# Row-tile attention layers: scores issued between two rounds of transposes, copies exchanged between VectorE and ScalarE, a second context buffer, and weights of the last layer folded during layer 2

## What was changed

1. In `step` of the row tiles TensorE issues the scores of tile k+3 between rounds 0 and 1 of tile k's transposes, and not after round 1 and the last product of tile k-1.
2. VectorE copies out the `ct` and `kt` items, ScalarE the `v` items; before, it was the other way round. ScalarE's first item (`v` or `zt`) comes after its copy of round 2, and no longer before the exponent.
3. The context of layer 0 and the transposed context of layer 1 have two buffers each, in turn, and SyncE's loads are unrolled by two.
4. The weights of layer 3 are no longer loaded and folded between layers 2 and 3: in each batch of layer 2 three 128x128 blocks are loaded, transposed at the end of the batch and multiplied in the first step of the next, two heads a batch.

```diff
@@ buffers
+        SPARE = RING * NK + 2 * CH * PAIR
+        NATS = [NAT[:, :, :], flat[0:CK, SPARE:SPARE + CH * D].rearrange("p (c d) -> p c d", c=CH)]
+        CTS = {0: [CT[:, :], CT[:, :]], 1: [CT[:, :], flat[:, SPARE:SPARE + NK]]}
-        wo3 = sb("wo3", [128, PAIRS, D])
...
@@ sync: layer 0 and the weights of layer 3
+            context(0, NATS[0], "nat_in00")
...
+            context(1, NATS[1], "nat_in01")
+            save(0)
+            with sp.Fori(0, NB // 2 - 1) as i:
+                for par in (1, 0):
+                    b = 2 * i + (2 - par)
+                    stand(sp, S("nat_used0"), b + PRIME)
+                    context(b + 1, NATS[1 - par], f"nat_in0{1 - par}")
+                    save(b)
+            save(NB - 1)
...
+            def weights3(b):
+                stand(sp, S("w3_turned"), b + PRIME)
+                sp.dma_start(W3r[:, 0, :], A["L3_xattn_Wq"][:, bass.ds(b * D, D)]).then_inc(S("w3_in"), 16)
+                sp.dma_start(W3r[:, 1:3, :], A["L3_xattn_Wkv"].rearrange("p (a n) -> p a n", a=2)
+                             [:, :, bass.ds(b * D, D)]).then_inc(S("w3_in"), 16)
+                stand(sp, S("w3_folded"), b + PRIME)
+                sp.dma_start(W3o, A["L3_xattn_Wo"][bass.ds(b * D, D), :]).then_inc(S("w3o_in"), 16)
@@ tensor: rows_pe, step
                     turn(i, k, 0)
+                    if not (isinstance(g, int) and g + ahead_of >= TILES_B * NB):
+                        scores(i, k + ahead_of)
                     turn(i, k, 1)
                     if not first:
                         gather(i, k - 1, 2)
-                    if not (isinstance(g, int) and g + ahead_of >= TILES_B * NB):
-                        scores(i, k + ahead_of)
                     item(i, k, 0)
                     turn(i, k, 2)
@@ tensor: top_pe (layer 2)
+                def turn_weights(b):
...
+                    for a in range(3):
+                        mm = pe.transpose(PS[:, 3, a * D:(a + 1) * D], W3r[:, a, :], ident[:, :])
+                    mm.then_inc(S("w3_turned"), 1)
+                def fold_weights(b):
...
+                    for a in range(2):
+                        of = slice(a * DH3, (a + 1) * DH3)
+                        pe.matmul(PS[:, 3, a * D:(a + 1) * D], W3T[of, 0, :], W3T[of, 1, :], start=True, stop=True)
+                        pe.matmul(PS[:, 3, (2 + a) * D:(3 + a) * D], W3T[of, 2, :], W3o[of, :],
+                                  start=True, stop=True).then_inc(S(("w3_half", "w3_folded")[a]), 1)
...
                     weigh(i, k)
+                    if j == 0 and not (isinstance(b, int) and b == 0):
+                        fold_weights(b - 1)
                     if j in (1, 2, 3) and not (isinstance(b, int) and b == NB - 1):
                         keys(i, k // NT + 1, j - 1)
+                    if j == NT - 1:
+                        turn_weights(b)
@@ tensor: between layers 2 and 3
-            pe.wait_ge(S("w_l3"), 32)
-            for i in range(24):
...
-                pe.transpose(PS[:, i % 4, 0:128], W3r[:, i * 128:(i + 1) * 128], ident[:, :])\
-                  .then_inc(S("w3t_ps"), 1)
-            for h in range(NH):
...
-            pe.wait_ge(S("gm_ready"), 2 * NH)
@@ scalar: rows_act
-                    if what and what[0] in ("ct", "kt", "zt"):
+                    if what and what[0] in ("v", "zt"):
                         evacuate(PS[:, 3, :], b + 1, (k // TILES_B + 1) % 2, what, items.number(b, what))
...
-                    item(i, k, 0)
                     if not (isinstance(g, int) and g + 2 >= TILES_B * NB):
                         exps(i, k + 2)
                     columns(i, k, 2)
+                    item(i, k, 0)
                     item(i, k, 1)
@@ scalar: top_act (layer 2)
+                def folded_out(b):
+                    act.wait_ge(S("w3_folded"), b + 1 + PRIME)
+                    act.activation(G3[:, bass.ds(2 * b, 2), :], PS[:, 3, 0:2 * D], ACT.Copy)
+                    act.activation(M3[:, bass.ds(2 * b, 2), :], PS[:, 3, 2 * D:4 * D], ACT.Copy)\
+                       .then_inc(S("w3_saved"), 1)
...
+                    if j == NT - 1:
+                        act.wait_ge(S("w3_turned"), b + 1 + PRIME)
+                        act.activation(W3T[:, :, :], PS[:, 3, 0:3 * D], ACT.Copy).then_inc(S("w3_out"), 1)
@@ vector: rows_dve, evacuate and item
+                    if kind == "ct":
+                        dve.tensor_copy(CT[:, at], PS[:, 3, 0:500]).then_inc(S(f"prep_out{layer}"), 1)
...
+                    elif layer == 0:
+                        dve.tensor_scalar(KTT[:, par, at], PS[:, 3, 0:500], colat[f"bk{n}"], None, ALU.add)\
                            .then_inc(S(f"prep_out{layer}"), 1)
                     else:
-                        add(b - 2, number)
+                        dve.tensor_copy(KTT[:, par, at], PS[:, 3, 0:500]).then_inc(S(f"prep_out{layer}"), 1)
...
-                    if what and what[0] in ("v", "y"):
+                    if what and what[0] in ("ct", "kt"):
                         evacuate(b + 1, (k // TILES_B + 1) % 2, what, items.number(b, what))
+                    elif what and what[0] == "y":
+                        add(b - 1, items.number(b, what))
```

More of the change, by code:

```diff
@@ L297, in megakernel @@
         VN = VV[0:CK, 0, 0:CH * NH * HW].rearrange("p (c h w) -> p c h w", c=CH, h=NH)
[L298 to L302, removed]
-        wo3 = sb("wo3", [128, PAIRS, D])
+        M3 = big[:, 7168:9216].rearrange("p (h d) -> p h d", h=NH)
+        Q3 = big[:, 0:7168].rearrange("p (h t) -> p h t", h=NH)
+        G3 = big[:, 4864:6912].rearrange("p (h d) -> p h d", h=NH)
+        W3AT = 5 * NK + 2 * CH * 128
+        W3r = flat[:, W3AT:W3AT + 3 * D].rearrange("p (a n) -> p a n", a=3)
+        W3T = flat[:, W3AT + 3 * D:W3AT + 6 * D].rearrange("p (a n) -> p a n", a=3)
+        W3o = flat[:, W3AT + 6 * D:W3AT + 7 * D]
         LT = sb("LT", [D, T])
@@ L369, in _ @@
                 sp.dma_start(dst[0][:, :], A[f"L0_xattn_{name}"]).then_inc(S("w_l0_matrices"), 16)
[L370 to L396, removed]
@@ new lines, in context, with save, transposed @@
+            def context(b, into, signal):
+                sp.dma_start(into, A["ctx_1024"][bass.ds(b, 1), :, :].rearrange(
+                    "a (p c) d -> p (a c) d", c=CH)).then_inc(S(signal), 16)
+            def save(b):
+                stand(sp, S("ct_made"), b + 1)
+                sp.dma_start(scratch[bass.ds(b, 1), :, :].rearrange("a p n -> p (a n)"),
+                             CT[:, :]).then_inc(S("ct_saved"), 16)
+            def transposed(b, into, signal):
+                sp.dma_start(into, scratch[bass.ds(b, 1), :, :].rearrange(
+                    "a p n -> p (a n)")).then_inc(S(signal), 16)
@@ new lines, in _ @@
+            context(0, NATS[0], "nat_in00")
+            sp.wait_ge(S("w_raw"), 16 * len(RAWS))
+            sp.wait_ge(S("mask_made"), 1)
+            sp.wait_ge(S("tw_ready"), len(RAWS))
+            context(1, NATS[1], "nat_in01")
[6 more added lines that the diff above has]
+                    save(b)
@@ new lines, in _ @@
+            save(NB - 1)
+            sp.wait_ge(S("ct_saved"), 16 * NB + 16)
+            sp.wait_ge(S("ct_used0"), NB)
+            sp.wait_ge(S("nat_used0"), NB + PRIME)
+            transposed(0, CTS[1][0], "ct_in10")
+            transposed(1, CTS[1][1], "ct_in11")
+            with sp.Fori(0, NB // 2 - 1) as i:
+                for par in (0, 1):
+                    b = 2 * i + par + 2
+                    stand(sp, S("ct_used1"), b - 1)
+                    transposed(b, CTS[1][par], f"ct_in1{par}")
@@ new lines, in _ @@
+            sp.wait_ge(S("ct_used1"), NB)
+            sp.wait_ge(S("moe_done"), 1)
+            with sp.Fori(0, NB) as b:
+                stand(sp, S("nat_used2"), b + PRIME)
+                context(b, NAT[:, :, :], "nat_in2")
+                stand(sp, S("k_ps2"), 3 * b + PRIME)
+                transposed(b, CT[:, :], "ct_in2")
+                weights3(b)
+            sp.wait_ge(S("nat_used2"), NB + PRIME)
+            with sp.Fori(0, NB) as b:
+                stand(sp, S("v3_ready"), 4 * b + PRIME)
+                stand(sp, S("xt_made"), b + PRIME)
+                context(b, NAT[:, :, :], "nat_in3")
@@ L411, in link @@
                 pool.wait_ge(S("pool_step"), n[0])
-            for name in ("nat_used0", "nat_used2", "v3_ready", "xt_made", "ct_used1", "k_ps2", "scores_out",
+            for name in ("nat_used0", "nat_used2", "v3_ready", "xt_made", "k_ps2", "w3_turned", "w3_folded", "scores_out",
                          "tail2", "tr_used2", "p_ready2", "tail0", "tail1", "tail3"):
@@ L524, in _ @@
             load(bs2[:, :], row(A["L2_ffn_bs2"]), "w_moe2")
-            load(wo3[:, :, :], A["L3_xattn_Wo"].rearrange("(j p) d -> p j d", p=128), "w_l3s")
             for dst, src, k in ((w1B, "ln1_w", 128), (b1B, "ln1_b", 128), (w2B, "ln2_w", NQ), (b2B, "ln2_b", NQ)):
@@ L578, in _ @@
             pool.wait_ge(S("moe_done"), 2)
```

(100 more changed lines are left out.)

## The computation

```python
# layer 0 (layer 1 is the same with a mask and without biases on q, k, v)
Q = _split_heads(q @ Wq + bq); K = _split_heads(k @ Wk + bk); V = _split_heads(v @ Wv + bv)
scores = jnp.einsum('bhqd,bhkd->bhqk', Q, K)
x = jnp.einsum('bhqk,bhkd->bhqd', jax.nn.softmax(scores, axis=-1), V)
return x.transpose(0, 2, 1, 3).reshape(q.shape[0], -1, D) @ Wo + bo
# layer 3: x is the context, latents the queries
q = latn @ Wq; kv = jnp.concatenate([xn, latn], axis=1) @ Wkv; k, v = jnp.split(kv, 2, axis=-1)
weight = jax.nn.softmax(jnp.einsum('bhld,bhnd->bhln', q * scale, k * scale), axis=-1)
out = jnp.einsum('bhln,bhnd->bhld', weight, v).transpose(0, 2, 1, 3).reshape(b, l, INNER) @ Wo
# the block
x = x + _L0_xattn_ref(_layernorm(x), ctx_1024, ctx_1024, ...)
x = x + _L0_ffn_ref(_layernorm(x), ...)
```

## The kernel as it stood

| | |
|---|---|
| time before, median of 3 | 2242.49 us (2236.07 to 2247.24) |
| profiled execution | 2246.58 us, span 2244.6 us |
| PE busy | 1759.1 us (78%) |
| DVE busy | 1516.1 us (68%) |
| ACT busy | 1004.7 us (45%) |
| POOL busy | 819.5 us (37%) |
| granted TensorE clock, mean | 0.86 of full |

### One profiled run, no edit

One profiled execution on the slowest core, in us unless ns is written; L12 is line 12 of the kernel. 1 busy time (PEld: TensorE's weight loads), 2 busy tenths in 40 slices (PEclk: granted clock), 3 DMA queues, 4 the chain that ended last, 5 costly groups with the idle time before them and its releaser, 6 DMA issues.

```text
span 2244.6 us, 33100 instructions
## 1 busy us (share of the span) xinstructions
PE 1759.1 (78%) x11160; PEld 1005.9 (45%) x11160; DVE 1516.1 (68%) x2619; ACT 1004.7 (45%) x1522; POOL 819.5 (37%) x397
## 2 busy tenths in 40 slices
PE   4999997699989795776766666775866888887887
PEld 2666665456656542333333333333343344444344
DVE  2566663155545535999999999994328887888872
ACT  3666664255656432444434444443244443343441
POOL 3000130000000002666666666663024755675642
PEclk8999997589999896778878877876878999999997
DMA  2101050000000002000000000000000000000000
GB/s 77 43 29 55 27 138 1 14 15 15 27 15 29 15 0 64 9 28 27 2 28 28 0 28 28 0 14 0 2 27 27 1 15 14 14 14 14 0 0 4
DMA packets 13971, 49.97 MB, mean 22 GB/s; under 512 B 2373, under 2 KB 5494, under 8 KB 13736
## 3 DMA queue, kind: packets, MB, share of 16 engines
q1 hardware_dynamic: 10088, 39.11, 5.3%
q0 software_dynamic: 3776, 9.50, 1.5%
HBM read 42.24 MB, written 6.37 MB: 22 GB/s over the span
## 4 chain that ended last, share of the span: by engine, by line
PE 39%; issue 25%; DVE 25%; ACT 6%; DMA 3%; DVEq 1%; POOL 1%; ACTq 0%; POOLq 0%; SPq 0%
DVE m L1947 6%; PE TR L733 6%; PE PS L717 5%; DVE VV L1951 5%; PE PS L832 4%; PE PO L751 3%; DVE NAT L1786 3%; DMA NAT<-in_ctx 2%; ACT ST L1315 2%; PE PS L1181 2%; PE PS L686 2%; DVE ST L1837 2%; PE PS L681 2%; PE PO L858 2%; PE PM L1169 2%
## 5 line engine op out<-in xcount | busy, mean ns | idle before, releaser
L1947 DVE MAX8 m<-VV 128x8 f32<-128x750 f32 x336 | 303.9, 932 | 16.8 <-DVE VV L1951 4.5
L556 POOL TENSOR_SCALAR ST<-ST,limit 128x1500 f32<-128x1500 f32 x56 | 227.6, 4065 | 237.6 <-DVE limit L1991 229.5
L987 PE MATMUL PS<-KTT,QP 128*128 128x500 f32 x336 | 236.5, 861 | 67.6 <-DVE nb L1974 66.4
L733 PE MATMUL TR<-ident,ST 112*125 112x112 f32 x1536 | 235.6, 286 | 29.2 <-ACT ST L1324 22.5
L456 POOL TENSOR_TENSOR QP<-ACC,hm 128x672 f32<-128x672 f32 x16 | 20.8, 1306 | 613.9 <-PE PS L717 465.7
L733 PEld LDWEIGHTS TR<-ident,ST 112*125 112x125 f32 x1536 | 199.7, 192 | 97.1 <-issue 64.7
L1951 DVE MATCH_REPLACE8 VV<-m,VV 128x750 f32<-128x750 f32 x224 | 206.2, 924 | 0.0
L1315 ACT ACTIVATE ST<-ST,least_r 112x1500 f32<-112x1500 f32 x128 | 196.7, 1537 | 11.0 <-DVE least_r L1676 9.7
L560 POOL TENSOR_TENSOR ST<-ST 128x1500 f32<-128x1500 f32 x56 | 188.2, 3360 | 16.1 <-POOL ST L556 16.1
L1461 ACT ACTIVATE ST<-PS 128x1500 f32<-128x1500 f32 x56 | 79.6, 1421 | 255.2 <-PE PS L987 255.2
L832 PE MATMUL PS<-QP,KTT 128*125 128x448 f32 (+1 forms) x416 | 187.6, 587 | 4.6 <-ACT ST L1391 3.8
(11 more groups left out here) (319 smaller groups left out, 3131.5 us busy)
## 6 DMA issues: line engine op xcount, KB each, us to landing
NAT<-in_ctx SPq DMA_DIRECT2D x24, 750.0 KB
CT<-ctx_transposed SPq DMA_DIRECT2D x16, 750.0 KB, 4.4
ctx_transposed<-CT SPq DMA_DIRECT2D x8, 750.0 KB, 3.3
big<-in_L_ffn_W POOLq DMA_DIRECT2D x2, 2048.0 KB, 16.5
big<-in_L_ffn_We POOLq DMA_DIRECT2D x2, 1024.0 KB, 7.2
ST<-in_L_xattn_Wkv POOLq DMA_DIRECT2D x1, 1024.0 KB, 5.8
ST<-in_mask_1x1xSxS_ik SPq DMA_DIRECT2D x2, 328.1 KB
wo<-in_L_xattn_Wo POOLq DMA_DIRECT2D x1, 512.0 KB, 14.6
```

The costliest lines, as they stand in the source:

```text
L556: pool.tensor_scalar(P[:, k % 2, :], SC[:, k % 2, :], limit[:, k % 2:k % 2 + 1], None, ALU.is_ge).then_inc(S("reached"), 1)
L733: mm = pe.transpose(TR[0:CK, (k + r) % 2, m * PAIR:(m + 1) * PAIR], RP[0:PAIR, k % RING, c * CK:(c + 1) * CK], ident[0:PAIR, 0:PAIR])
L987: mm = pe.matmul(PS[:, n, 0:500], QP[:, par, 128 * j:128 * j + 128], KTT[:, par, n * 500:(n + 1) * 500], start=True, stop=True)
L1947: return mark(dve.max(into[:, 8 * r:8 * r + 8], of))
```

## Timing with the edit

Run time went up by 1.0%.

The changed kernel takes 2267.22 us (median of 4, 2262.14 to 2268.02) against 2243.97 us beside it (median of 4): ratio 1.0104, 95% interval 1.0073 to 1.0135. It is slower by 23 us, 5 us above the forecast range of 2220 to 2262 us.

A forecast was written before the change was run, and what follows sets the result against it. TensorE was taken to bound the row tiles of layers 0 and 1, VectorE layer 2. The sum 2242.5 - 9 + 24 - 18.5 + 2 = 2241 gave a forecast of 2240 us, range 2220 to 2262.

The forecast's parts named there:

- Layer 0 loses 24 us: Layer 0 row tiles: a batch takes 42.3 us, 3.3 more, times seven, plus 5 for the last, less 4 for a context load.
- late emptying of the bank: Layer 0, steps 0 to 2: VectorE empties the shared PSUM bank after middle copy and take; second item starts at 2.95 us.
- Layer 1 saves 9 us: Layer 1: early scores fill TensorE's 0.87 us wait; 2 us saved on each of seven batches, 5 lost in the last.
- No more folding between layers 2 and 3: Between layers 2 and 3: layer 3's norm no longer waits behind loading and folding its weights; about 18.5 us go.
- Folding inside layer 2: Layer 2, bound by VectorE: the folding work for layer 3's weights moved there costs 2 us.
- The strongest way to the other side: New loop and late emptying hold more steps: layer 1 gains nothing, layer 0 loses 35 us, 2261 us; slower given 0.29.

## Review

### Why the prediction was wrong

**The cause.** The changed kernel is 23 us slower because two of its parts, exchanged copies and early scores, cost 38 us together. Two other effects nearly cancel: with the fold gone from between layers 2 and 3, 19.7 us are saved there, and layer 2 takes 19.3 us more for loads issued late. With both the copies and the order of the scores given back the kernel takes 2229 us, with only the order new 2226 us, with only the copies exchanged 2217 us, and with both new 2267 us. So on the whole kernel each alone saves 3 and 12 us, and the pair costs 38. The loss is in layer 0: with both parts new its attention ends at 399 us of the profiled run, with only the order new at 365, with only the copies new at 371, with neither at 356, so that the parts alone cost 9 and 15 us there and the pair 43. In layer 1 each saves, and the pair saves least: the stretch takes 395.5 us with neither, 385.1 with the new order, 374.9 with the exchanged copies and 389.7 with both. Either part alone takes away TensorE's wait of 0.87 us behind a key copy, so the second has none left to take; early scores also lengthen a step with one value item from 4.30 to 4.49 us and a step without items from 3.65 to 4.07.

The mechanism of layer 0 is VectorE's order of work. A step has two items that pass through one PSUM bank. With the scores issued early they are ready before VectorE's middle copy, so VectorE goes from that copy straight into the take of 1.72 us, and the copies that it took over from ScalarE stand behind it. In step 1, with 0.9 us of output work also ahead, a context transpose that TensorE had finished at 152.8 us of the profiled run was copied out from 154.93, and TensorE stood 1.44 us before its second item. With the scores late, TensorE has them to issue during the same stretch; with the copies on ScalarE and the scores early, the bank is emptied at once (ScalarE began 0.04 us after TensorE's last transpose). The Trainium skill, PSUM — Partial Sum Buffer, section Engine vs sequencer instructions, says that the queues of ScalarE and VectorE are strictly first in, first out; the trace agrees, with a copy that could have begun at 152.8 us and began at 154.93, when the take ahead of it was over.

**Point by point.** The prediction summed 2242.5 - 9 (layer 1) + 24 (layer 0) - 18.5 (folding between layers 2 and 3 gone) + 2 (folding inside layer 2) = 2241 us, and gave 2240 us with 2220 to 2262.

- *Layer 0 loses 24 us, a batch going from 39.0 to 42.3.* The late emptying of the bank was right, and near in its sizes. The second item was to start 2.95 us after the second round of transposes, and in step 0 it starts 2.94 after that round's end; step 1 was put at 0.9 us more, and is 0.8 more (3.75 us); step 3 was put at 1.1 us more, and grew from 4.6 to 5.8. The size was short: 33.4 us. An undisturbed batch takes 43.1 us, not 42.3. A likely part of that is the rounds of transposes that now start apart, which the forecast does not price; no run separates it. In some batches TensorE's clock fell as well (below), 1.6 to 1.9 us each time, three times in the profiled run. And 5.6 us are lost before the first middle copy (63.0 us for 57.4), for which the forecast had no term, while the last batch lost 0.3 us and not 5.
- *Layer 1 saves 9 us: 2 us on each of seven batches, 5 lost in the last.* Measured 11.9 us in the two profiled runs, but that this is near 9 is luck: the run of before has two steps there of 9.84 and 7.65 us, in which TensorE stood 5.2 us for nothing that the profile shows. Against the kernel with copies and order given back, which lacks them, the stretch goes from 395.5 to 389.7, 5.8 us saved. The three key steps were to fall from 5.6 to 4.5 us each; they fell to 4.67, 4.88 and 5.36, together 1.9 us saved and not 3.3, and a steady batch saved about 0.9 us, not 2. The third holds the head output too, which waits up to 0.5 us for VectorE's key copy. The last batch lost 1.8 us and not 5.
- *No more folding between layers 2 and 3: 18.5 us.* Measured 19.7 us.
- *Folding inside layer 2, bound by VectorE: 2 us.* This is the step that failed most: layer 2 and its start took 19.3 us more. The sum priced the new work in a layer that VectorE bounds, and that price was right, near nothing: with only the loads put in another order, layer 2 from first to last tile takes 648.5 us for 648.7. It did not price SyncE's program. The first context loads now stand behind the wait for the feed-forward part, so that the keys waited 9.2 us for them at the start (7.6 us later to the first tile); and each batch's context loads stand behind the wait for the fold of the batch before, so that nine tiles of VectorE waited 14.5 us. Putting those loads in the order of need gave 17 us back (2267 to 2250), in the profiled runs 9.9 before the first tile and 11.9 behind it, against 7.4 us more in layer 0 at a lower granted clock.
- *The strongest way to the other side, 2261 us,* named layer 1 gaining nothing and layer 0 losing 35 us. The second half nearly came true (33.4 us); the first did only in so far as layer 1 gained 5.8 us and not 9. The time went past 2261 us by way of layer 2, which no rival named.

Had layer 2 been priced at 19 us, the sum would have been 2258 us, inside the range; the rest is for the most part layer 0's 9 us.

What stays open: why the clock fell in some batches and not in others with the same waits; where the last 0.8 us of a batch of layer 0 come from; and why the first middle copy comes 5.6 us later. That copy comes at 55.2 us with neither part, at 59.9 with only the copies exchanged, and at 63.0 with only the early scores, as with both.

### What to carry to other kernels

A copy that is moved to another engine also moves behind what that engine does at that point of its program: read the receiving engine's timeline from the moment at which the buffer is full, and ask again when a second part of the change alters when that engine's large operation can start. Where two parts of a change touch the same loop, time them in the four combinations: neither of these two is bad alone over the whole kernel, and in layer 1 they removed the same wait. And price a queue of loads as any engine: a load behind a wait for new work holds back every load after it, here 17 us for a fold whose own work was free.

### What the runs showed of the hardware

TensorE's granted clock fell from the full level (2.4 GHz) to the half level (1.2 GHz, a granted 0.50 from 288 to 291 us) after short waits that did not always have that effect. The granted clock of two stretches of layer 0 in the kernel after, both behind the same wait of 1.44 us in step 1 (columns: stretch and its length, busy time and instructions of PE, PEld, DVE, ACT and POOL, granted clock, DMA share, GB/s):

```profile
243.20:247.50 4.30, 3.58 (x25) 1.97 (x26) 1.77 (x5) 0.54 (x1) 0.00 (x0) 1.00 0.43 179
...
287.20:291.30 4.10, 4.08 (x12) 1.84 (x12) 0.74 (x1) 0.54 (x1) 0.00 (x0) 0.58 0.45 187
```

In the first the key item takes 1.11 us, in the second 1.64, and the second step is 8.56 us long, not 6.93:

```profile
243.92 1.11 PE L719 MATMUL PS<-CT,wk 128*128 128x500 f32 x2 [1.44 <-DVE CT L1751]
...
287.22 1.64 PE L719 MATMUL PS<-CT,wk 128*128 128x500 f32 x2 [1.44 <-DVE CT L1751]
```

Over layer 0 the mean granted clock was 0.97 with both parts of the change, and 0.99 before and with either part given back. In the profiled run with both parts and layer 2's loads reordered it was 0.94, and four batches had a step 1 of 8.5 to 9.0 us. So a wait in a stage that TensorE fills costs its length and, at times, some 1.6 us of slow clock on top.
